# A, router and W of a routed FFN as one product of 1168 columns in three chunks

### Which function is being tuned?

```python
x = x + tanh(g_xattn[0]) * autocorrelation(layernorm(x), ctx, ctx)   # FFTs, top 9 lags, softmax
y = layernorm(x)
base_out = einsum("btd,od->bto", y, base_W) + base_b
logits   = einsum("btd,nd->btn", y, router_W) + router_b             # 15 logits
probs    = softmax(logits);  topk_p, topk_i = top_k(probs, 8)
w = sum of topk_p onto expert_map[topk_i]                            # 8 expert weights
h = einsum("btd,erd->bter", y, A)                                    # 8 x 16 columns
x = x + tanh(g_ffn[0]) * (base_out + 2.0 * einsum("bter,eor->bto", h * w[..., None], B))
# second layer: softmax attention and another low-rank FFN
```

### What does the change do?

The high and low parts of A, router and W become one pair of tiles, 1168 columns wide, and their product with y runs in three chunks of 390, 390 and 388 columns: A, the router and the first 246 columns of W go to `ps_h`, the others to the two halves of `ps_ffn`. The low-rank product runs in three parts with the cuts of W (246, 390, 388 columns); its first part goes to the columns of `ps_h` from 0 on, so VectorE adds the first W columns before it, and the addition to `x2` is now four operations. The first chunk starts behind the first half of the split y; the transposes of y swap their PSUM tiles. The transform of Q moves ahead of the transposes of w, and ScalarE copies the first half of the transposed y in between the two halves of the scaling of w. In the router, three products become two, with `scalar_tensor_tensor`.

```diff
-        wh, wl = sb("w_hi", [P, KT, D], FR), sb("w_lo", [P, KT, D], FR)
-        arh, arl = sb("ar_hi", [P, KT, AR], FR), sb("ar_lo", [P, KT, AR], FR)
+        arwh, arwl = sb("ar_w_hi", [P, KT, AR + D], FR), sb("ar_w_lo", [P, KT, AR + D], FR)
...
+        EDGES = (0, AR + W_CUTS[0], AR + W_CUTS[1], AR + D)
+        W_OUT = (ps_h[:, AR:EDGES[1]], ps_f[:, 0:EDGES[2] - EDGES[1]], ps_f[:, HALF:HALF + EDGES[3] - EDGES[2]])
+        LORA_OUT = ps_h[:, 0:W_CUTS[0]]
+        W_COLS = (slice(0, W_CUTS[0]), slice(W_CUTS[0], W_CUTS[1]), slice(W_CUTS[1], D))
...
@@ ScalarE, period
                 if has(b - 1):
-                    yt_out(b - 1, 0)
                     yt_out(b - 1, 1)
...
                     scale_w(b + 1, 0)
+                if has(b):
+                    yt_out(b, 0)
+                if has(b + 1):
                     scale_w(b + 1, 1)
...
@@ VectorE
-            def keep_probs():
-                chr_.wait()
-                chr_.add(nc.vector.tensor_scalar(pm[:, :], lg2[:, :], NEG_TEST, pinv[:, 0:1], ALU.is_lt, ALU.mult))
-
             def kept_probs():
                 chr_.wait()
-                chr_.add(nc.vector.tensor_tensor(pm[:, :], pm[:, :], pe_[:, :], ALU.mult))
+                chr_.add(nc.vector.scalar_tensor_tensor(pm[:, :], lg2[:, :], NEG_TEST, pe_[:, :],
+                                                        ALU.is_lt, ALU.mult))
 
             def probs_of_experts():
                 chr_.wait()
-                chr_.add(nc.vector.tensor_tensor(poh[:, :, :], onehot[:, :, :],
-                                                 pm[:, :].unsqueeze(1).to_broadcast([P, E, NR]), ALU.mult))
+                chr_.add(nc.vector.scalar_tensor_tensor(poh[:, :, :], onehot[:, :, :], pinv[:, 0:1],
+                                                        pm[:, :].unsqueeze(1).to_broadcast([P, E, NR]),
+                                                        ALU.mult, ALU.mult))
...
-            def x2_step(b):
-                dve.wait_ge(lora_mm, b + 1)
+            def x2_main_0(b):
+                dve.wait_ge(ar_mm, b + 1)
                 dve.wait_ge(x1b_r, b + 1)
-                nc.vector.scalar_tensor_tensor(x2[:, :], ps_f[:, :], tg[:, 1:2], x2[:, :],
+                nc.vector.scalar_tensor_tensor(x2[:, W_COLS[0]], W_OUT[0], tg[:, 1:2], x2[:, W_COLS[0]],
                                                ALU.mult, ALU.add).then_inc(x2_r, 1)
+
+            def x2_step(b, n):
+                dve.wait_ge(lora_mm, 3 * b + n + 1)
+                if n == 0:
+                    dve.wait_ge(x2_r, 4 * b + 1)
+                nc.vector.scalar_tensor_tensor(x2[:, W_COLS[n]], LORA_OUT if n == 0 else W_OUT[n], tg[:, 1:2],
+                                               x2[:, W_COLS[n]], ALU.mult, ALU.add).then_inc(x2_r, 1)
...
                     ht_low(b - 1)
+                    x2_main_0(b - 1)
...
-                    x2_step(b - 1)
+                    x2_step(b - 1, 0)
+                    x2_step(b - 1, 1)
+                    x2_step(b - 1, 2)
...
@@ TensorE
             def transpose_y(b):
...
-                    if over(b, 1) and h == 0:
-                        pe.wait_ge(ht_lo, b)
+                    if over(b, 1):
+                        if h == 0:
+                            pe.wait_ge(x2_r, 4 * (b - 1) + 2)
+                        else:
+                            pe.wait_ge(ht_lo, b)
                     for k in range(4):
-                        ins = nc.tensor.transpose((ps_t, ps_h)[h][:, blk(k)], y[:, blk(4 * h + k)],
+                        ins = nc.tensor.transpose((ps_h, ps_t)[h][:, blk(k)], y[:, blk(4 * h + k)],
...
+            def ar_and_w(b, n, ks):
+                if n == 0:
+                    pe.wait_ge(yt_lo, 2 * b + 1)
+                    if not over(b, 1):
+                        pe.wait_ge(stage_lo, len(SPLITS))
+                elif ks[0] == 0 and over(b, 1):
+                    pe.wait_ge(x2_r, 4 * (b - 1) + n + 2)
+                out = ps_h[:, 0:EDGES[1]] if n == 0 else W_OUT[n]
                 for k in ks:
-                    for h in range(2):
-                        ins = exact3(nc, ps_f[:, cols(h)], (yh[:, k, :], yl[:, k, :]),
-                                     (wh[:, k, cols(h)], wl[:, k, cols(h)]), k == 0, False)
-                if ks[-1] == KT - 1:
-                    ins.then_inc(main_mm, 1)
+                    if n == 0 and k == KT // 2:
+                        pe.wait_ge(yt_lo, 2 * b + 2)
+                    ins = exact3(nc, out, (yh[:, k, :], yl[:, k, :]),
+                                 (arwh[:, k, EDGES[n]:EDGES[n + 1]], arwl[:, k, EDGES[n]:EDGES[n + 1]]),
+                                 k == 0, n == 0 and k == KT - 1)
+                if ks[-1] == KT - 1 and n != 1:
+                    ins.then_inc((ar_mm, None, main_mm)[n], 1)
...
+            def lora(b, n):
+                if n == 0:
+                    pe.wait_ge(ht_lo, b + 1)
+                    pe.wait_ge(x2_r, 4 * b + 1)
+                exact3(nc, LORA_OUT if n == 0 else W_OUT[n], (hth[:, :], htl[:, :]),
+                       (bh[:, W_COLS[n]], bl[:, W_COLS[n]]), n == 0, True).then_inc(lora_mm, 1)
...
@@ TensorE, period
+                if has(b + 1):
+                    q_cyc(b + 1)
                 if has(b):
                     weights_back(b)
-                if has(b + 1):
-                    q_cyc(b + 1)
                 if has(b - 1):
-                    a_and_router(b - 1)
+                    ar_and_w(b - 1, 0, range(KT))
...
-                    ffn_main(b - 1, range(0, 1))
+                    ar_and_w(b - 1, 1, range(0, 2))
...
-                    ffn_main(b - 1, range(1, 3))
+                    ar_and_w(b - 1, 1, range(2, 6))
                     transpose_h(b - 1)
                 if has(b):
                     inverse(b, 0)
                 if has(b - 1):
-                    ffn_main(b - 1, range(3, 4))
+                    ar_and_w(b - 1, 1, range(6, 8))
...
-                    ffn_main(b - 1, range(4, 5))
+                    ar_and_w(b - 1, 2, range(0, 2))
+                    lora(b - 1, 0)
...
-                    ffn_main(b - 1, range(5, 8))
-                    lora(b - 1)
+                    ar_and_w(b - 1, 2, range(2, 8))
+                    lora(b - 1, 1)
+                    lora(b - 1, 2)
```

More of the change, by code:

```diff
@@ L19 @@
 AR = ER + NR + 1
+W_CUTS = (246, 636)
 TOPK = int(2 * np.log(L))
@@ L180, in correlation_and_routed_ffn @@
         pool_x, pool_y = sem("pool_x"), sem("pool_y1")
-        SPLITS = [(w_t[k], D, wh[:, k, :], wl[:, k, :]) for k in range(KT)]
+        EDGES = (0, AR + W_CUTS[0], AR + W_CUTS[1], AR + D)
+        W_OUT = (ps_h[:, AR:EDGES[1]], ps_f[:, 0:EDGES[2] - EDGES[1]], ps_f[:, HALF:HALF + EDGES[3] - EDGES[2]])
+        LORA_OUT = ps_h[:, 0:W_CUTS[0]]
+        W_COLS = (slice(0, W_CUTS[0]), slice(W_CUTS[0], W_CUTS[1]), slice(W_CUTS[1], D))
+        SPLITS = [(w_t[k], D, arwh[:, k, AR:AR + D], arwl[:, k, AR:AR + D]) for k in range(KT)]
         SPLITS += [(b_t, D, bh[:, :], bl[:, :])]
-        SPLITS += [(ar_t[:, 0:KT // 2, :], KT // 2 * AR, arh[:, 0:KT // 2, :], arl[:, 0:KT // 2, :]),
-                   (ar_t[:, KT // 2:KT, :], KT // 2 * AR, arh[:, KT // 2:KT, :], arl[:, KT // 2:KT, :])]
+        SPLITS += [(ar_t[:, 0:KT // 2, :], KT // 2 * AR, arwh[:, 0:KT // 2, 0:AR], arwl[:, 0:KT // 2, 0:AR]),
+                   (ar_t[:, KT // 2:KT, :], KT // 2 * AR, arwh[:, KT // 2:KT, 0:AR], arwl[:, KT // 2:KT, 0:AR])]
         STAGES = [zi, x1, x2, zr]
@@ L272, in store @@
             def store(b):
-                sp.wait_ge(x2_r, b + 1)
+                sp.wait_ge(x2_r, 4 * (b + 1))
                 sp.nop(nofuse=True)
@@ L440, in ht_out @@
                 if over(b, 1):
-                    act.wait_ge(lora_mm, b)
+                    act.wait_ge(lora_mm, 3 * b)
                 nc.scalar.activation(hth[:, :], ps_t[:, 0:P], ACT.Copy).then_inc(ht_hi, 1)
@@ L477, in yt_out @@
                     act.wait_ge(main_mm, b)
-                nc.scalar.activation(yh[:, span(h), :], (ps_t, ps_h)[h][:, :].rearrange("p (k t) -> p k t", t=P),
+                nc.scalar.activation(yh[:, span(h), :], (ps_h, ps_t)[h][:, :].rearrange("p (k t) -> p k t", t=P),
                                      ACT.Copy).then_inc(yt_hi, 1)
@@ L536, in _ @@
         def _(dve):
-            chy, cht, chr_ = Chain(dve, dve_y, 2), Chain(dve, dve_t, 7), Chain(dve, dve_r, 8)
+            chy, cht, chr_ = Chain(dve, dve_y, 2), Chain(dve, dve_t, 7), Chain(dve, dve_r, 7)
             def setup():
@@ L661, in yt_low @@
                 dve.wait_ge(yt_hi, 2 * b + h + 1)
-                nc.vector.tensor_tensor(yl[:, span(h), :], (ps_t, ps_h)[h][:, :].rearrange("p (k t) -> p k t", t=P),
+                nc.vector.tensor_tensor(yl[:, span(h), :], (ps_h, ps_t)[h][:, :].rearrange("p (k t) -> p k t", t=P),
                                         yh[:, span(h), :].bitcast(FP), ALU.subtract).then_inc(yt_lo, 1)
@@ L746, in period @@
                     inverse_exp_sum(b - 1)
```

(15 more changed lines are left out.)

### What did one profiled run look like?

One profiled execution on the slowest core, in us unless ns is written; L12 is line 12 of the kernel. 1 busy time (PEld: TensorE's weight loads), 2 busy tenths in 40 slices (PEclk: granted clock), 3 DMA queues, 4 the chain that ended last, 5 costly groups with the idle time before them and its releaser, 6 DMA issues.

```text
span 1366.5 us, 23345 instructions
## 1 busy us (share of the span) xinstructions
PE 1258.2 (92%) x7360; PEld 1085.6 (79%) x7360; DVE 999.2 (73%) x2243; ACT 727.6 (53%) x1449; POOL 598.9 (44%) x583
## 2 busy tenths in 40 slices
PE   3589999999999999657999999999999999999976
PEld 2467777777777776546899989999999999999975
DVE  3788888888888886267776677667866776677642
ACT  5755555555555532056656555655555555555521
POOL 2555555555555543144453345334533453345310
PEclk9799999999999999888999999999999999999997
DMA  6322232333222220132111011101111111111000
GB/s 236 109 70 86 88 97 87 100 108 107 91 85 85 85 54 31 64 139 93 47 47 47 31 61 46 46 31 61 48 44 33 59 56 36 39 54 62 1 16 31
DMA packets 42683, 92.64 MB, mean 68 GB/s; under 512 B 4752, under 2 KB 22288, under 8 KB 42640
## 3 DMA queue, kind: packets, MB, share of 16 engines
q1 hardware_dynamic: 42640, 92.11, 21.0%
HBM read 62.67 MB, written 16.78 MB: 58 GB/s over the span
## 4 chain that ended last, share of the span: by engine, by line
PE 40%; DVE 10%; issue 4%; ACT 2%; POOL 0%; DVEq 0%; DMA 0%; POOLq 0%; ACTq 0%
PE ps_t L1544 6%; PE ps_f L83 6%; PE ps_f L85 6%; PE ps_f L84 6%; PE ps_o L83 3%; PE ps_o L85 3%; PE ps_o L84 3%; DVE neg_row_max L1365 3%; PE ps_s L83 3%; PE ps_s L84 3%; PE ps_s L85 2%; DVE probs_t_lo L1379 2%; DVE bn L1331 1%; DVE x L1387 1%; DVE y_t_lo L1392 1%
## 5 line engine op out<-in xcount | busy, mean ns | idle before, releaser
L1138 POOL TENSOR_SCALAR probs<-probs,row_inv,tanh_gates 128x1024 f32<-128x1024 f32 x128 | 153.7, 1201 | 228.8 <-DVE row_inv L1372 223.9
L1226 ACT ACTIVATE probs_t_hi<-ps_t 128x512 fp32r<-128x512 f32 x256 | 138.8, 595 | 119.0 <-PE ps_t L1544 118.9
L1365 DVE TENSOR_REDUCE neg_row_max<-ps_s 128x1 f32<-128x1024 f32 x128 | 155.5, 1215 | 61.3 <-PE ps_s L85 61.1
L1217 ACT ACTIVATE probs<-ps_s,neg_row_max 128x1024 f32<-128x1024 f32 x128 | 143.4, 1120 | 58.3 <-DVE neg_row_max L1365 58.3
L1379 DVE TENSOR_TENSOR probs_t_lo<-ps_t,probs_t_hi 128x512 fp32r<-128x512 f32 x256 | 163.8, 681 | 9.7 <-ACT probs_t_hi L1226 9.5
L83 PE MATMUL ps_o<-probs_t_hi,v_t_lo 128*128 128x256 f32 x512 | 152.8, 298 | 3.7 <-DVE x L1387 3.7
L1544 PE MATMUL ps_t<-ident,probs 128*128 128x128 f32 x1024 | 138.7, 277 | 15.0 <-DVE probs_t_lo L1379 8.3
L1544 PEld LDWEIGHTS ps_t<-ident,probs 128*128 128x128 f32 x1024 | 117.3, 141 | 43.9 <-POOL probs L1138 16.6
L85 PE MATMUL ps_o<-probs_t_hi,v_t_hi 128*128 128x256 f32 x512 | 145.6, 284 | 0.0
L84 PE MATMUL ps_o<-probs_t_lo,v_t_hi 128*128 128x256 f32 x512 | 145.5, 284 | 0.0
L83 PE MATMUL ps_f<-a_w_hi,y_t_lo 128*128 128x384 f32 x384 | 134.7, 351 | 3.8 <-ACT ps_f L1260 1.7
(11 more groups left out here) (208 smaller groups left out, 3230.4 us busy)
## 6 DMA issues: line engine op xcount, KB each, us to landing
x_ln<-in_x SPq DMA_DIRECT2D x16, 512.0 KB, 3.4
ctx<-in_ctx SPq DMA_DIRECT2D x16, 512.0 KB, 4.1
x_res<-in_x SPq DMA_DIRECT2D x16, 512.0 KB, 4.0
x_dram<-x SPq DMA_DIRECT2D x16, 512.0 KB, 2.9
x2in<-x_dram SPq DMA_DIRECT2D x16, 512.0 KB, 3.2
ctx_stage<-in_ctx SPq DMA_DIRECT2D x16, 512.0 KB, 4.1
ctx_stage<-in_ctx_t SPq DMA_DIRECT2D x16, 512.0 KB, 3.8
out<-z SPq DMA_DIRECT2D x16, 512.0 KB, 2.7
```

Of the source, the lines that this page charges most:

```text
L1138: nc.gpsimd.tensor_scalar(pr[n % 2][:, :], pr[n % 2][:, :], rinv[:, n:n + 1], tg[:, 0:1], ALU.mult, ALU.mult).then_inc(prob_r, 1)
L1217: nc.scalar.activation(pr[n % 2][:, :], ps_s[n % 2][:, :], ACT.Exp, bias=nmx[:, n:n + 1], accum_out=rsum[:, n:n + 1]).then_inc(exp_r, 1)
L1226: nc.scalar.activation(pth[g % 2][:, 4 * h:4 * h + 4, (n % GT) * P:(n % GT + 1) * P], ps_t[h][:, :].rearrange("p (k t) -> p k t", t=P), AC ...
L1365: nc.vector.tensor_reduce(nmx[:, n:n + 1], ps_s[n % 2][:, :], AX.X, ALU.max, negate=True).then_inc(max_r, 1)
```

### How fast was the old version?

| what | value |
|---|---|
| median of 3 runs | 1366.94 us (1366.92 to 1368.96) |
| the profiled execution's own time | 1368.35 us |
| its span in the profile | 1366.5 us |
| TensorE matmuls busy, whole span | 1258.2 us (92%) |
| VectorE, ScalarE, GpSimd busy, whole span | 999.2, 727.6, 598.9 us |
| 290.0 to 321.9 us (one period): TensorE, VectorE, ScalarE, GpSimd busy | 31.37, 28.35, 17.89, 17.09 us |
| granted TensorE clock from 100 to 480 us | 1.00 |
| VectorE waiting for the FFN product (L719), 100 to 480 us | 20.5 us in 12 waits |
| VectorE's products in the router chain, mean of one: L686, L690, L694 | 0.69, 1.22, 2.44 us |
| the same three in one period end at | 317.38, 318.63, 321.09 us |
| GpSimd's operations then (L327, L329, L323) end at | 317.35, 318.60, 320.95 us |

### What happened to the run time?

Change in run time: -0.29%.

| | before | after |
|---|---|---|
| median of 20 runs | 1368.65 us (1366.46 to 1373.72) | 1365.54 us (1359.44 to 1369.26) |
| span of the profiled execution | 1366.5 us | 1365.3 us |
| first matmul of the second layer starts at | 587.59 us | 584.12 us |

The ratio is 0.9971, with a 95% interval from 0.9958 to 0.9984: about 4 us faster, where 22 were forecast.

A forecast was written before the change was run, and what follows sets the result against it. The prediction took TensorE's own instruction stream to bound the first half: 1367 - 15 (equal widths) - 8 (wait for h) + 1 (switch between matmul kinds) = 1345 us, 8 times in 10 between 1337 and 1357.

The forecast's parts named there:

- Equal chunks save 0.93 us a batch, 15 us: TensorE's 72 matmuls with y: equal widths take 12.7 us instead of 13.6, saving 0.93 us a batch, 15 in sixteen.
- Each small product is held until a GpSimd operation finishes: VectorE's chain before the weighted h: three small products end with GpSimd operations; the largest takes 2.43 us for 120 elements.
- With two products instead of three, h is ready 2.4 us earlier and its wait goes, 8 us: VectorE's chain: h about 2.4 us earlier, TensorE asks only about 1 us earlier; 0.53 us wait goes, about 8 us.
- TensorE's own work decides, and the two terms add: First half: TensorE's matmuls busy 31.4 of 31.9 us a period; 15 us from equal widths plus 8 from the wait.
- One more change between full-precision and split matmuls costs 0.1 us: TensorE: one more such switch costs an estimated 0.1 us a batch, or 1 to 2 us.
- The strongest way to no gain: new waits of y's and w's transposes, 1.7 us a period: y's transposes wait for VectorE's first x2 piece, w's for a ScalarE scaling; 1.7 us in fifteen periods gives 1370 us.

### Why was the prediction wrong?

The main cause of the small gain: the router's small products on VectorE were still held by GpSimd's 2.4 us operation (the low part of Q, `q_lo`), and the loop through VectorE that this closes set the period of the pipeline, 32.1 us a batch, whatever TensorE saved. With that one operation moved behind the second half of z in GpSimd's order and nothing else altered, the changed kernel took 1340.5 us, 0.978 of the kernel before, and the period fell to 30.25 us.

- *Equal chunks save 0.93 us a batch, 15 us.* Nearly right in size, wrong in effect. A matmul of 390 columns starts every 0.178 us (0.1765 was worked out). With Q's low part moved in both kernels, a full period takes 30.97 us in the kernel before and 30.25 us in the changed one, 0.72 us less. That 16.7 us in all lie between these two kernels (1357.2 and 1340.5), close to the 15, is partly luck: in the two profiles twelve full periods give only 8.6 us, and the places where the pipeline fills and drains give another 11.3. With Q's low part where it was, the saved time turned into waits: TensorE's wait for the weighted h grew from 0.53 to 0.77 us a period, and about 0.5 us came up ahead of y's transposes.
- *Each small product is held until a GpSimd operation finishes.* Right. A product of 120 elements a row took 2.43 us beside Q's low part, and 0.28 us with no GpSimd operation beside it, when Q's low part was moved in the kernel before.
- *With two products instead of three, h is ready 2.4 us earlier and its wait goes, 8 us.* This is the step that failed: in the changed kernel h was not early, and its wait grew. The step is true of the kernel before: with the two products put into it alone it took 1358.0 us, 0.9914 of the time, and the wait was gone, worth 11.7 us by the medians rather than 8. But the prediction took the products' place against GpSimd from the old trace, and the change moves it. The merged first chunk takes 24 matmuls at 0.178 in place of 24 at 0.110 us, 1.6 us more between y and the spectrum of w that the router's chain follows on VectorE. GpSimd follows ScalarE's work on x and the context, and was put off less: counted from the start of y's transposes (304.68 us before, 305.45 after), the reciprocal ahead of the products came 1.54 us later, GpSimd's work on z 0.83 us. So the reciprocal started 0.42 us after GpSimd began with z's real part before (316.47 and 316.05 us), and 1.13 us after it in the changed kernel (318.78 and 317.65). It ended just as that operation did, so the two products met the next two, and the last was again Q's low part, to its end. This shift is read from the two traces; no run alters it alone. That one product fewer no longer counted is shown: with the three products put back into the changed kernel, the period grew only from 32.11 to 32.40 us.
- *TensorE's own work decides, and the two terms add.* Between 100 and 480 us TensorE was busy for 374.4 us before and 364.1 us after, and the period did not shrink: both terms lie on one loop. From the router VectorE works without a break for 14 us up to its first late x2 piece, y's transposes wait for that piece, and the next router round follows from them. As long as this loop is longer than TensorE's own work, what TensorE saves is given back. Taking the wait at y's transposes away, by an earlier x2 piece, brought nothing (0.9982 of the kernel before, against 0.9971 for the change): 5.7 us of waits came up at the transposes of w.
- *One more change between full-precision and split matmuls costs 0.1 us.* Near enough: the first matmul behind w's transposes starts 0.26 us ahead of the next (308.56 and 308.82 us), the later ones 0.178.
- *The strongest way to no gain: new waits of y's and w's transposes, 1.7 us a period.* It had one place right, y's transposes waiting for an x2 piece, but took it for a cost of its own; it showed as about 0.5 us, as a sign of the late router round. In the changed kernel the trace shows no wait at w's transposes between 100 and 480 us.

What gain there is lies where the pipeline drains: from y's transposes at 464 us (466 after) to the second layer 118.1 us in place of 123.4, while eleven full periods before took 353.2 in place of 350.6. Neither the router's products nor Q's low part bring most of it: with the three products put back that stretch took 119.3 us, and its part from the next transposes of y on took 85.9 us with Q's low part moved and with it in its place, against 91.5 before. Which of the other parts of the change brings it, no run shows.

The Trainium skill ("SBUF — State Buffer", section "Who interferes with whom") says that a VectorE instruction with two SBUF inputs contends with a GpSimd instruction that reads SBUF, and that the shared ports over which they contend are an exclusive lock. The traces agree: products with two SBUF inputs end 0.0 to 0.2 us after the GpSimd operation that was running, and the `tensor_tensor` of 120 elements takes 0.28 us when none is.

### What carries over to other kernels?

A short operation that takes many times what its size asks for, and ends when another engine's operation ends, is being held; its price is what it happens to meet, so a change that shifts the two engines against each other alters the price without touching the operation. Before adding up two gains, look whether both lie on one loop between engines: then the longer side sets the period, and a wait removed at one place can come up at another. A cheap cure here was the order on the engine that holds: one line moved in GpSimd's order brought 1.9% on top of the change (0.9782 against 0.9971), which by itself had brought 0.3%.

### What did the runs show of the hardware?

It is not only products of two tensors that are held: a `tensor_scalar` on 15 columns, with one tensor and a column of scalars as inputs, took 0.31 us when it started 0.28 us before the end of GpSimd's operation (the kernel before with Q's low part moved), and 1.24 us when it started 0.08 us after one began (the changed kernel with three products). With 246 columns, a split-precision matmul starts every 0.113 us, hardly slower than the 0.110 us with 144: the three of the low-rank product's first part start at 298.76, 298.87 and 298.99 us in the changed kernel, and the next matmul at 299.10. So from 144 to 246 columns the width cost almost nothing here, while from 390 to 512 columns the pitch went from 0.178 to 0.229 us.
